# Router logits of a block-gated feed-forward made transposed, copied out, and turned back by two small products

**Profile.** The page is one execution under the profiler, slowest core; times in us unless marked ns, Lnnn a source line. Parts: engine busy times, 40 slices in busy tenths (PEclk is TensorE's granted clock), DMA queues, the critical chain, the costliest instruction groups (busy, mean ns, idle before and its releaser), DMA issues.

```text
span 213.3 us, 4735 instructions
## 1 busy us (share of the span) xinstructions
PE 169.9 (80%) x1765; PEld 129.7 (61%) x1765; DVE 144.6 (68%) x405; ACT 120.9 (57%) x207; POOL 98.4 (46%) x169
## 2 busy tenths in 40 slices
PE   0049558877999777998668989699996999978994
PEld 0037334545676345654545549588795787968993
DVE  4978999776598997884486686668465343855312
ACT  2599953765965929987685603663636645320220
POOL 7861013102649364695835304753357533650451
PEclk9999997999999957999999799999999999999998
DMA  5687999322000005000000000000000000000001
GB/s 191 204 302 213 121 108 111 37 84 120 3 0 2 5 0 197 5 3 5 3 0 3 5 0 3 2 2 3 29 28 0 3 25 25 3 0 28 26 0 49
DMA packets 6206, 10.38 MB, mean 49 GB/s; under 512 B 1670, under 2 KB 5158, under 8 KB 5801
## 3 DMA queue, kind: packets, MB, share of 16 engines
q1 hardware_dynamic: 5033, 9.04, 18.4%
q10 hardware_dynamic: 1088, 1.05, 1.5%
q0 software_dynamic: 64, 0.00, 0.1%
HBM read 6.75 MB, written 1.05 MB: 37 GB/s over the span
## 4 chain that ended last, share of the span: by engine, by line
PE 42%; DVE 23%; ACT 12%; POOL 10%; issue 7%; DMA 4%; POOLq 0%; DVEq 0%; SPq 0%; ACTq 0%
PE PS L1397 7%; PE PS L1390 5%; PE PS L1329 5%; PE PS L1228 4%; PE PS L1315 3%; ACT xn L529 3%; PE PS L1363 3%; DVE bn L729 2%; DMA x<-in_W2T 2%; POOL W_l L488 2%; DVE g_h L1020 2%; DMA x<-in_x 2%; DVE xb L958 2%; ACT swT_s L638 2%; POOL g_l L512 2%
## 5 line engine op out<-in xcount | busy, mean ns | idle before, releaser
L512 POOL TENSOR_TENSOR g_l<-cx,g_h 128x256 fp32r<-128x256 f32 x32 | 23.6, 745 | 33.7 <-DVE g_h L1020 33.7
L687 ACT ACTIVATE prob<-PS 128x384 f32<-128x384 f32 x64 | 28.1, 490 | 18.8 <-PE PS L1316 18.0
L928 DVE TENSOR_REDUCE negm<-PS 128x2 f32<-128x512 f32 (+1 forms) x48 | 31.8, 686 | 9.7 <-PE PS L1294 8.9
L397 POOL TENSOR_SCALAR_AFFINE_SELECT prob<-prob 128x256 f32<-128x256 f32 x64 | 25.0, 408 | 21.1 <-ACT prob L687 20.9
L702 ACT ACTIVATE cx<-PS 128x256 f32<-128x256 f32 x32 | 12.3, 385 | 38.2 <-PE PS L1390 27.2
L1397 PE MATMUL PS<-W_h,g_h 128*128 128x256 f32 x64 | 19.9, 311 | 2.6 <-ACT cx L702 2.4
L425 POOL TENSOR_TENSOR rstd<-vare,half_neg 128x2 f32<-128x2 f32 x16 | 11.2, 697 | 23.4 <-DVE vare L725 23.3
L1020 DVE CAST g_h<-cx 128x256 fp32r<-128x256 f32 x32 | 11.0, 350 | 14.7 <-ACT cx L702 14.4
L1291 PE MATMUL PS<-caus_b,ident_b 128*128 128x256 bf16 (+1 forms) x48 | 15.7, 327 | 4.6 <-DVE negm L928 3.5
L1390 PE MATMUL PS<-wT_h,W_h 128*128 128x256 f32 x64 | 17.9, 280 | 0.0
L1390 PE MATMUL PS<-wT_h,W_l 128*128 128x256 f32 x64 | 17.9, 280 | 0.0
(11 more groups left out here) (204 smaller groups left out, 476.3 us busy)
## 6 DMA issues: line engine op xcount, KB each, us to landing
swT_s<-in_swT SPq DMA_DIRECT2D x1, 2048.0 KB, 7.8
kst<-prob SPq DMA_DIRECT2D x4, 512.0 KB, 14.0
x<-in_W1T SPq DMA_DIRECT2D x1, 1024.0 KB, 4.8
x<-in_W2T SPq DMA_DIRECT2D x1, 1024.0 KB, 4.7
out<-x SPq DMA_DIRECT2D x8, 128.0 KB, 1.7
x<-in_x ACTq DMA_DIRECT2D x2, 256.0 KB, 4.4
x<-in_x SPq DMA_DIRECT2D x2, 256.0 KB, 4.0
cx<-in_ctx SPq DMA_DIRECT2D x2, 256.0 KB, 6.2
```

Source lines behind the costliest of these rows:

```text
L397: return nc.gpsimd.affine_select(out=ap, in_=ap, pattern=pattern, base=base, channel_multiplier=mul, compare_op=op, fill=fill)
L512: nc.gpsimd.tensor_tensor(g_l[:, m, :], gT[:, n % 2, :], g_h[:, m, :].bitcast(F32), ALU.subtract).then_inc(g_low, 1)
L687: nc.scalar.activation(prob[:, u % NPROB, :], PS[:, 3 + u % 2, 0:S + P], ACT.Exp, scale=ATT_SCALE).then_inc(exp_done, 1)
L928: nc.vector.tensor_reduce(to, PS[:, n % 2, :].rearrange("p (h k) -> p h k", k=keys), AX.X, ALU.max, negate=True).then_inc(max_done, 1)
```

**Starting point.**

| what | value |
|---|---|
| median of 3 runs | 217.46 us (217.01 to 217.65) |
| the profiled execution's own time | 215.09 us |
| its span | 213.3 us |
| TensorE (PE) busy | 169.9 us, 80% |
| VectorE (DVE) busy | 144.6 us, 68% |
| ScalarE (ACT), GpSimd (POOL) busy | 120.9 us, 98.4 us |
| mean granted TensorE clock | 0.965 |
| chain that ended last, by engine | PE 42%, DVE 23%, ACT 12%, POOL 10% |
| the old logit products (L1363) on that chain, batches 0 to 3 | 1.44, 1.29, 1.29 and 1.50 us |
| PE busy in 139.40:154.50 (the steps of slot 3) | 15.10 of 15.10 us |
| PE busy in 165.00:179.50 (the steps of slot 4) | 14.12 of 14.50 us |
| PE and DVE busy in 112.00:128.00 (the steps of slot 2) | 13.97 and 11.63 of 16.00 us |

**Task.**

```python
def _L1_ffn_ref(x, Wr, br, W1, W2):       # x: 4 x 256 tokens, 256 features; Wr: 16 x 256
    prob = jax.nn.softmax(xf @ Wr.T + br, axis=-1)
    _, idx = jax.lax.top_k(prob, 4)
    mask = zeros((n, 16)).at[arange(n)[:, None], idx].set(1.0)
    h = jnp.einsum('nf,ibf->nib', xf, W1b)                # 16 blocks of 64
    h = jax.nn.gelu(h, approximate=False) * mask[:, :, None]
    return jnp.einsum('nib,fib->nf', h, W2b)
```

**Patch.** The router's two halves come to stand side by side in one tile of 32 columns, `wr_hl`. In `block_logits` they are now the stationary operand and the 256 tokens move: two products with both halves against wT_h, and two with the high half alone (16 columns) against wT_l, all into one bank of 32 partitions by 256. VectorE copies that bank out (`logits_t`). Two products, one per token tile, take `logits_t` stationary and a 32 by 16 matrix of two stacked identities moving, in plain float32; they turn the logits back and add the two halves. `block_logits` stays at step 8 of the slot's block steps; the copy is at 9, the two products at 10, and VectorE's seven picking steps begin at 10 where they began at 9.

```diff
-        wr_h, wr_l = (sbuf(n, [P, C, E1], F32R) for n in ("wr_h", "wr_l"))
+        wr_hl = sbuf("wr_hl", [P, C, 2 * E1], F32R)
+        wr_h, wr_l = wr_hl[:, :, 0:E1], wr_hl[:, :, E1:2 * E1]
+        both_halves = sbuf("both_halves", [2 * E1, E1])
...
+        logits_t = late[0:2 * E1, 3 * S:4 * S]
...
+            nc.vector.tensor_tensor(both_halves[:], ident[0:2 * E1, 0:E1], ident[0:2 * E1, E1:2 * E1], ALU.add)
...
+                if step == -1:
+                    dve.wait_ge(r1t_ps, b + 1)
+                    nc.vector.tensor_copy(logits_t, PS[0:2 * E1, 7, 0:S]).then_inc(bank7_read, 1)
+                    bank7[0] += 1
+                    return
...
-                    if 9 <= block_step(s, i) < 16 and blocks:
-                        choose_blocks(s - 2, block_step(s, i) - 9)
+                    if 9 <= block_step(s, i) < 17 and blocks:
+                        choose_blocks(s - 2, block_step(s, i) - 10)
...
             def block_logits(b):
                 bank7()
+                for c in range(C):
+                    nc.tensor.matmul(PS[0:2 * E1, 7, 0:S], wr_hl[:, c, :], wT_h[:, c, :], start=(c == 0), stop=False, skip_group_check=True)
+                for c in range(C):
+                    last = nc.tensor.matmul(PS[0:E1, 7, 0:S], wr_hl[:, c, 0:E1], wT_l[:, c, :], start=False, stop=(c == C - 1), skip_group_check=True)
+                last.then_inc(r1t_ps, 1)
+
+            def logit_sums(b):
+                bank7()
                 for t in range(TB):
-                    n = 0
-                    for c in range(C):
-                        for l, r in ((wT_h, wr_h), (wT_h, wr_l), (wT_l, wr_h)):
-                            last = nc.tensor.matmul(PS[:, 7, E1 * t:E1 * (t + 1)], l[:, c, P * t:P * (t + 1)], r[:, c, :],
-                                                    start=(n == 0), stop=(n == 3 * C - 1))
-                            n += 1
+                    last = nc.tensor.matmul(PS[:, 7, E1 * t:E1 * (t + 1)], logits_t[:, P * t:P * (t + 1)], both_halves[:], start=True, stop=True)
                 last.then_inc(r1_ps, 1)
...
                     if block_step(s, i) == 8 and blocks:
                         block_logits(s - 2)
+                    if block_step(s, i) == 10 and blocks:
+                        logit_sums(s - 2)
```

More of the change, by code:

```diff
@@ L242, in gated_blocks @@
             "score_ps", "exp_done", "prob_done", "pv_ps", "oT_done", "o_ps", "x3_done"))
-        w_done, wT_ps, wT_done, r1_ps, drop_done, dropT_ps, dropT_done, bank7_read = (sem(n) for n in (
-            "w_done", "wT_ps", "wT_done", "r1_ps", "drop_done", "dropT_ps", "dropT_done", "bank7_read"))
+        w_done, wT_ps, wT_done, r1t_ps, drop_done, dropT_ps, dropT_done, bank7_read = (sem(n) for n in (
+            "w_done", "wT_ps", "wT_done", "r1t_ps", "drop_done", "dropT_ps", "dropT_done", "bank7_read"))
+        r1_ps = sem("r1_ps")
         ff_ps, gelu_done, g_high, g_low, y_ps, res_done, out_done = (sem(n) for n in (
@@ L877, in _ @@
             dve.wait_ge(in_wr, 16)
-            link(nc.vector.tensor_copy(wr_h[:], wr_s[:]))
-            nc.vector.tensor_tensor(wr_l[:], wr_s[:], wr_h[:].bitcast(F32), ALU.subtract).then_inc(wr_split, 1)
+            link(nc.vector.tensor_copy(wr_h, wr_s[:]))
+            nc.vector.tensor_tensor(both_halves[:], ident[0:2 * E1, 0:E1], ident[0:2 * E1, E1:2 * E1], ALU.add)
+            nc.vector.tensor_tensor(wr_l, wr_s[:], wr_h.bitcast(F32), ALU.subtract).then_inc(wr_split, 1)
             dve.wait_ge(expert_bd2, 1)
```

**Outcome.** Run time went up by 0.56%.

The changed kernel takes 217.48 us (median of 20 runs, 215.77 to 220.25), the kernel before on the same chip 216.57 us (20 runs). The ratio is 1.0056, 95% interval 1.003 to 1.0083: about 1.2 us slower (0.0056 x 216.57), where 1.2 us faster was forecast. The two medians alone are 0.91 us apart; the ratio leaves out the executions in a slower state, more than 1.5% above the fastest of their kernel.

The account below looks back on a forecast made before the run. The prediction took TensorE's instruction order as the bound where the change acts. Slots 3, 4 and the last were to gain 0.4 us each, slot 2 nothing: 1.2 us in sum, forecast 216.2 us, range 215.2 to 217.5 us.

Parts of the forecast that it names:

- TensorE has output products that cover the copy: Between block steps 8 and 10, TensorE's output products were to cover VectorE's added copy of 256 columns, about 0.42 us.
- In slot 2 the copy costs what TensorE saves: In slot 2 the chain ends on VectorE, where the copy was to cost what TensorE saves: nothing gained.
- TensorE saves 0.45 us for each batch: Per batch TensorE was to give up 1.36 us of old products and pay 0.91 us for new ones: 0.45 us saved.
- Slots 3, 4 and the last keep most of it: Where TensorE sets the pace, slots 3, 4 and the last were to keep most of 0.45 us, counted as 0.4 each.
- The way to the other side that was named: Late drop or TensorE waiting for the copy would lose about 0.2 us in each of four slots: 218.3 us; slower 0.11.

**Why the prediction was wrong.**

**The cause.** The forecast was 1.2 us faster; the kernel became about 1.2 us slower (ratio 1.0056). The main cause is that TensorE, which takes its products in the program's order, now stops in the middle of slots 2 and 3 for VectorE's copy of the transposed logits, and that copy stands behind other work in VectorE's queue. In slot 3 TensorE is idle 0.76 us ahead of the turning products (the two small ones that turn the logits back). That makes a loss of 0.44 us (17.60 against 17.16 us) of what would have been a saving of about 0.4 us. One run shows it as the cause: with the copy given to ScalarE in these two slots, and nothing else changed, slot 3 took 16.77 us, slot 2 19.84 in place of 20.52 at the same clock, and the kernel came to ratio 0.9984 (0.9946 to 1.0021). Another rules out VectorE's added work as the cause: the same copy put into the kernel before, with no product waiting for it, left slot 3 at 17.17 us. Two more show the place: with the new form in slots 4 and 5 alone the ratio was 0.997 (0.9934 to 1.0006), with it in slots 2 and 3 alone 1.0051 (1.0022 to 1.0081).

**"TensorE has output products that cover the copy": the step that failed.** The reasoning took the copy's length, about 0.42 us, as all that had to be covered. The length was right (407 ns), and in slot 3 TensorE had 1.05 us of work between the transposed logits (complete at 147.67) and the turning products (148.72). What counts is when the copy can start: VectorE worked without a gap on a row maximum, its parts and a result until 149.1, and the copy was done at 149.42, 1.75 us after the logits. Before the change the same queue held back only the picking of the blocks, on which TensorE does not wait until the end of the steps; now it holds back TensorE. In slots 4 and 5 VectorE was idle when the logits came, the copy was done within 0.45 us, and there the step held.

**"In slot 2 the copy costs what TensorE saves": wrong in size and in reason.** Slot 2 lost 0.87 us at a clock of 0.91 to 0.92 (20.21 against 19.34), and 0.54 us at 0.83 (20.52 against 19.98). The extra VectorE work was not the reason: the same copy put into the kernel before cost nothing there (19.10 against 19.34 us). Two waits of TensorE were new, 0.94 us for the parts of the row maxima and 0.37 us for the copy. The first is the saving handed back: the twelve old products had kept TensorE busy while VectorE made those parts. It stayed, at 0.65 us, when ScalarE made the copy, and then slot 2 was 0.14 us below the old form (19.84 against 19.98 at clock 0.83). Without the copy and the turning products slot 2 still took 19.30 us at a clock of 0.82, so part of the saving does count there.

**"TensorE saves 0.45 us for each batch": right in kind, too large.** In slot 3 the old twelve took 1.34 us from their first to the next product (145.50 to 146.84). The four new ones take 0.49 (147.01 to 147.50, forecast 0.47), the turning products 0.54 (149.48 to 150.02, forecast 0.44). That leaves 0.31 us. In the steps that saw no new wait the slots kept 0.38 us (slot 4) and 0.22 us (last). The turning products were priced with weight loads of 32 columns at 110 ns; theirs have 128 columns and take 186 ns, overlapped in part, so 0.135 us each.

**"Slots 3, 4 and the last keep most of it": right for slot 4, half for the last.** The run that had the new form only there was 0.3% faster, with an interval that just reaches no change; the slots, at full clock, are clearer (15.33 against 15.71 us, 8.85 against 9.07). Slot 3 went the other way.

**The way to the other side that was named, 0.2 us net lost in each of four slots by a wait before the sums or by late picks, had the right wait in it** but not its place or size: it is in two slots, up to 0.76 us. The prediction had drop, the finished picks, near 178.1 us and compared that with its transposed copy at 178.44; the transposes that need drop began at 178.12 already, so there was hardly any room. Even so late picks did not hold TensorE up: in slot 4 drop was ready 0.16 us ahead of the transposes. They did so only when the turning products were moved two steps later, and that new wait, 0.7 us in two slots, ate most of what the move gave back.

**The time itself was near by luck.** The measured 217.48 us lies just inside the stated 215.2 to 217.5 us, because the forecast started from 217.46 us, the median of three runs of the kernel before. Twenty runs have it at 216.57 us.

**What stays open.** At equal clocks the slots add up to a loss of 0.4 to 0.7 us: slot 2 +0.54 to +0.87, slot 3 +0.44, slot 4 -0.38, the last -0.21. The measured loss is 1.2 us with an interval of 0.65 to 1.8 us. For the new form in slots 2 and 3 alone the two agree: 1.0 to 1.3 us from the slots, 1.1 us from the ratio, and a mean granted clock of 0.968 over its twelve executions where the kernel before had 0.967 over 52, so that loss is not one of clock. Over its 20 executions the changed kernel had 0.963. In those 52 executions, the ones near 0.982 had a median of 214.6 us and the ones near 0.966 216.3, which makes 0.003 of clock worth about 0.3 us, an estimate; whether the 0.003 is the change's or chance is not shown.

The profiled run of the changed kernel also has a stretch at half clock in slot 4 (granted clock 0.90 over those steps, 16.81 us where 15.33 us were seen at 1.00). The kernel before with the extra copy had such a stretch in the same slot (0.90, 16.59 us) and was no slower overall, so it needs no new products to come about; nor do the runs rule out that it takes part in the rest. The Trainium skill, "TensorE: Matmul & The Clock Gate", section "Part 1: The HAM clock gate (the 'warmup' mystery)", says that a gate sets the array's clock by how busy it has lately been; the runs here do not tell whether the changed product mix moved these stretches.

**Where a semaphore stands between two engines.** The Trainium skill, "Trainium Architecture — The Big Picture", section "What this means for kernel authors", says that a matmul doesn't hold up a VectorE copy unless a semaphore stands between them. The traces show the same seen from the product: the VectorE copy that no product waited for left slot 3 at 17.17 us (17.16 before), and the one that the turning products waited for left TensorE idle 0.76 us.

**What to carry to other kernels.**

Before a product is made to wait for an engine within a stage, look up in the timeline what that engine has in its queue at that moment, and in each stage apart: a 0.4 us copy that TensorE could cover was done 1.75 us after its data in one stage and 0.44 us after it in another. Here work added to a second engine was free where nothing waited for it in order (slot 3 grew by 0.01 us), and a hand-over there and back was cheap on the engine that was idle then, ScalarE. And where long products of one engine hide another engine's work, shortening them can turn into a wait, as 0.94 us did in slot 2.

**What the runs showed of the hardware.**

- A plain float32 weight load of 32 rows by 128 columns took 186 ns, hardly less than the 192 ns of 128 rows by 128 columns in the kernel before; 128 rows by 32 columns took 109 ns and by 16 columns 94 ns. The Trainium skill, "TensorE: Matmul & The Clock Gate", section "LDWEIGHTS (loading the stationary operand)", says that the columns set a load's time and the rows do not. The first pair agrees. The times do not fall in proportion to the columns, though: an eighth of the columns took half of the time.
- Moving 256 columns under 32 or 16 stationary ones and 16 columns under 128 cost TensorE nearly the same each: four in 0.49 us and twelve in 1.34 us, 0.12 and 0.11 us. So what exchanging the moving and the stationary operand saved came from the number of products, four for twelve.
- The 32 x 256 copy out of PSUM took 0.35 us on ScalarE and 0.41 us on VectorE; the 128 x 256 one on VectorE took 0.42 us.
